# Attention scores from two fp32r parts in two row tiles of 64 rows, instead of three bf16 parts over 97 rows

## The edit

q and k are split into two fp32r parts, and three products of parts take the place of six: 48 rows, and with the mask and the maxima 52. Two heads stand side by side, one in rows 0 to 51, the other in rows 64 to 115, and each score product takes 49 or 52 rows of one half, as a row tile of 64 rows (`tile_position`). A use now holds one head and two query tiles, so both of its products lie in the same row tile, and the next use takes the other. `scores_T` puts its two heads into the two row tiles. Each stacking transfer is issued for one half of the rows; the bytes of a stacked q or k stay the same, with half the rows of twice the width. The rows of ones come from memsets on VectorE and GpSimd before the stacking, in place of transfers; the maxima of a unit go by two transfers instead of one. The middle part, with its subtraction and its cast, is gone. Stacking buffers for q are two instead of three.

```diff
-ROWS = 100
-ONE_ROW, MAX_ROW = 96, 97
+ROWS = 52
+ONE_ROW, MAX_ROW = 48, 49
+ROW_TILE = 64
+PAIRS = H // 2
...
-Q_PARTS = (0, 1, 2, 0, 1, 0)
-K_PARTS = (0, 0, 0, 1, 1, 2)
+Q_PARTS = (0, 0, 1)
+K_PARTS = (0, 1, 0)
...
-        mbias = sb("mbias", [1, NB, S], BF16)
+        mbias = sb("mbias", [1, NB, S], F32R)
         flagf = sb("flagf", [1, 1], F32)
         flag = sb("flag", [1, 1], I32)
-        nmax = sb("nmax", [P, 2, 4, QT], F32)
-        nmsp = sb("nmsp", [P, 2, 3, 4 * QT], BF16)
-        nmrest = sb("nmrest", [P, 2, 4 * QT], F32)
-        nmT = sb("nmT", [96, 2, P], BF16)
+        nmax = sb("nmax", [P, 2, 2, 2, QT], F32)
+        nmsp = sb("nmsp", [P, 2, 2, 3, 2 * QT], BF16)
+        nmrest = sb("nmrest", [P, 2, 2, 2 * QT], F32)
+        nmT = sb("nmT", [96, 2, P], F32R)
...
-            qst = view(r_qst, 0, [UNITS * 4, S], BF16)
-            r_split = sb1("r_split", [P, 7168], F32)
-            ksp = view(r_split, 0, [KC, 3, NB * KB], BF16)
-            rest = view(r_split, 1536, [2, BLK])
-            qsp = view(r_split, 2560, [3, 3, S], BF16)
-            numer = view(r_split, 4608, [S])
-            recips = view(r_split, 5632, [S])
-            denom = view(r_split, 6656, [HC * S // P])
-            kst = sb1("kst", [P, H, NB, KB], BF16)
+            qst = view(r_qst, 0, [NB * PAIRS, S])
+            r_split = sb1("r_split", [P, 6144], F32)
+            ksp = view(r_split, 0, [KC, 2, NB * KB], F32R)
+            qsp = view(r_split, 2048, [2, 2, S], F32R)
+            numer = view(r_split, 4096, [S])
+            recips = view(r_split, 5120, [S])
+            kst = sb1("kst", [P, PAIRS, NB, KB], F32)
...
-                USES.append(("scores", u, s_ // 2, s_ % 2))
+                USES.append(("scores", u, s_ // 4, s_ // 2 % 2, s_ % 2))
...
+            sp.wait_ge(k_ones, 1)
             for b in range(NB):
-                sp.dma_start(kst[ONE_ROW:ONE_ROW + 1, :, b, :],
-                             mbias[0:1, b:b + 1, S - KB:S].to_broadcast([1, H, KB])).then_inc(rows_dma, 16)
-
-            def stack_q(b, c, products):
+                for at in (0, ROW_TILE):
+                    sp.dma_start(kst[at + ONE_ROW:at + ONE_ROW + 1, :, b, :],
+                                 mbias[0:1, b:b + 1, S - KB:S].bitcast(F32).to_broadcast([1, PAIRS, KB])).then_inc(rows_dma, 16)
...
+            def stack_q(b, c):
                 sp.wait_ge(lo_done, SPLITS.index(("q", b, c, 1)) + 1)
-                for n in products:
-                    sp.dma_start(qst[n:ONE_ROW:PRODUCTS, H * b + HC * c:H * b + HC * (c + 1), :],
-                                 qsp[:, (2 * b + c) % 3, Q_PARTS[n], :]).then_inc(q_dma[2 * b + c], 16)
+                sp.wait_ge(k_ones, 2 * b + c + 1)
+                pairs = slice(PAIRS * b + 4 * c, PAIRS * b + 4 * (c + 1))
+                for n in range(PRODUCTS):
+                    for at in (0, ROW_TILE):
+                        sp.dma_start(qst[at + n:at + ONE_ROW:PRODUCTS, pairs, :],
+                                     qsp[at:at + ROW_TILE, c, Q_PARTS[n], :].bitcast(F32)).then_inc(q_dma[2 * b + c], 16)
...
-                sp.dma_start(qst[MAX_ROW:ROWS, 4 * u:4 * u + 4, :], nmT[:, u % 2, :]).then_inc(m_dma, 16)
+                for h in range(2):
+                    sp.dma_start(qst[ROW_TILE * h + MAX_ROW:ROW_TILE * h + ROWS, 2 * u:2 * u + 2, :],
+                                 nmT[48 * h:48 * (h + 1), u % 2, :].bitcast(F32)).then_inc(m_dma, 16)
...
-            def low_parts(n):
-                pool.wait_ge(mid_done, n + 1)
-                parts = parts_of(SPLITS[n])
-                nc.gpsimd.tensor_tensor(parts[:, 2, :], rest[:, n % 2, :], parts[:, 1, :], ALU.subtract).then_inc(lo_done, 1)
...
+            nc.gpsimd.memset(kst[:, :, :, :], 1.0).then_inc(k_ones, 1)
+            for n in range(1, 4):
+                nc.gpsimd.memset(qst[:, 4 * n:4 * (n + 1), :], 1.0).then_inc(k_ones, 1)
+            split(0)
...
+            def of_head(ap, at, rows, pair, cols):
+
+                return ap[at:at + rows, pair, cols].bitcast(F32R)
 
             def scores(bank, b, g, i, tile):
 
-                return nc.tensor.matmul(bank, at_head(qst[0:MAX_ROW, :, P * tile:P * (tile + 1)], 16 * b + 4 * g + i),
-                                        at_head(kst[0:MAX_ROW, :, b, :], 4 * g + i), start=True, stop=True)
+                at = ROW_TILE * (i % 2)
+                return nc.tensor.matmul(bank, of_head(qst, at, MAX_ROW, PAIRS * b + 2 * g + i // 2, slice(P * tile, P * (tile + 1))),
+                                        of_head(kst[:, :, b, :], at, MAX_ROW, 2 * g + i // 2, slice(0, KB)),
+                                        start=True, stop=True, tile_position=(at, 0))
...
             def scores_T(slot_, b, g, k):
 
                 half, pr, kt = chunk_of(k)
-                for i in range(2 * pr, 2 * pr + 2):
-                    last = nc.tensor.matmul(PS[:, 2 * slot_ + i % 2, :],
-                                            at_head(kst[0:ROWS, :, b, P * kt:P * (kt + 1)], 4 * g + i),
-                                            at_head(qst[0:ROWS, :, BLK * half:BLK * (half + 1)], 16 * b + 4 * g + i),
-                                            start=True, stop=True)
+                for i in range(2):
+                    at = ROW_TILE * i
+                    last = nc.tensor.matmul(PS[:, 2 * slot_ + i, :],
+                                            of_head(kst[:, :, b, :], at, ROWS, 2 * g + pr, slice(P * kt, P * (kt + 1))),
+                                            of_head(qst, at, ROWS, PAIRS * b + 2 * g + pr, slice(BLK * half, BLK * (half + 1))),
+                                            start=True, stop=True, tile_position=(at, 0))
                 return last
...
+                    for j in range(2):
+                        last = scores(PS[:, 4 + n % 3, KB * j:KB * (j + 1)], u // 4, u % 4, 2 * pr + h, 2 * qq + j)
...
+                if it[:3] == ("q", 1, 0):
                     act.wait_ge(q_half, N_Q)
                     act.wait_ge(q_dma[0], N_Q)
+                if it[:3] == ("q", 1, 1):
+                    act.wait_ge(q_dma[1], N_Q)
                 nc.scalar.copy(parts_of(it)[:, 0, :], PS[:, bank_of[it], :]).then_inc(hi_done, 1)
...
-            def middle_parts(n):
-                n = SPLITS.index(ITEMS[n])
-                act.wait_ge(rest_done, n + 1)
-                nc.scalar.copy(parts_of(SPLITS[n])[:, 1, :], rest[:, n % 2, :]).then_inc(mid_done, 1)
-
-            walk(item=lambda n, k: from_bank(n) if k == KC - 1 else None, split=middle_parts, sum=silu_exp)
+            walk(item=lambda n, k: from_bank(n) if k == KC - 1 else None, sum=silu_exp)
...
+            nc.vector.memset(qst[:, 0:4, :], 1.0).then_inc(q_ones, 1)
...
-            def rest_of(n):
+            def low_part(n):
                 it = SPLITS[n]
                 parts = parts_of(it)
                 dve.wait_ge(hi_done, n + 1)
-                if n >= 2:
-                    dve.wait_ge(lo_done, n - 1)
-                nc.vector.tensor_tensor(rest[:, n % 2, :], PS[:, bank_of[it], :], parts[:, 0, :],
-                                        ALU.subtract).then_inc(rest_done, 1)
-                if n < ITEMS_FIRST:
-                    dve.wait_ge(rest_done, n + 1)
-                    nc.vector.tensor_copy(parts[:, 1, :], rest[:, n % 2, :]).then_inc(mid_done, 1)
+                nc.vector.tensor_tensor(parts[:, 1, :], PS[:, bank_of[it], :], parts[:, 0, :],
+                                        ALU.subtract).then_inc(lo_done, 1)
...
-                    nc.vector.tensor_reduce(nmax[:, u % 2, 2 * pr:2 * pr + 2, qt],
+                    nc.vector.tensor_reduce(nmax[:, u % 2, h, pr, 2 * qq:2 * qq + 2],
...
-    qk = qkv[:, :2 * C].reshape(C, 2, KC, HC, D).transpose(0, 1, 2, 4, 3).reshape(C, 2 * C)
+    qk = qkv[:, :2 * C].reshape(C, 2, KC, HC // 2, 2, D).transpose(0, 1, 2, 4, 5, 3).reshape(C, 2 * C)
```

More of the change, by code:

```diff
@@ L124, in cond_block @@
         PS = ctx.enter_context(nc.psum_tensor("PS", [P, 8, BLK], F32))
+        denom = sb("denom", [P, HC * S // P], F32)
         warm = sb("warm", [P, 1], F32)
@@ L200, in cond_block @@
         dve_step = sem("dve_step")
-        g_x, g_proj, g_hi, g_mid, g_lo, g_kdma = (sem(n) for n in ("g_x", "g_proj", "g_hi", "g_mid", "g_lo", "g_kdma"))
+        g_x, g_proj, g_hi, g_lo, g_kdma = (sem(n) for n in ("g_x", "g_proj", "g_hi", "g_lo", "g_kdma"))
         g_mx, g_red, g_min = (sem(n) for n in ("g_mx", "g_red", "g_min"))
@@ L235, in cond_block @@
         LAST_PIECES = ((0, 2), (2, 3), (3, 4))
-        N_Q = len(Q_PARTS) * 16
-        G_KDMA = 16 * (KC * len(K_PARTS) + NB)
+        N_Q = 2 * len(Q_PARTS) * 16
+        N_K = 2 * len(K_PARTS) * 16
+        G_KDMA = 16 * 2 * (KC * len(K_PARTS) + NB)
         PRODUCTS = len(Q_PARTS)
@@ L245, in parts_of @@
             _, b, c, half = item
-            return qsp[:, (2 * b + c) % 3, :, half * BLK:(half + 1) * BLK]
+            return qsp[:, c, :, half * BLK:(half + 1) * BLK]
         USES = []
@@ L370, in general_pe @@
```

(116 more changed lines are left out.)

54 lines of the change are left out of this document (24 added, 30 removed).

## The program it belongs to

```python
def _attention(x, node_mask, qkv_w, proj_w, proj_b):
    q, k, v = ...                                   # (b, 16 heads, 1024, 16)
    scores = jnp.einsum('bhnd,bhmd->bhnm', q, k) * scale
    scores = jnp.where(mask, scores, -jnp.inf)      # True: the key is kept
    attn = jax.nn.softmax(scores, axis=-1)
    out = jnp.einsum('bhnm,bhmd->bhnd', attn, v)
    return out.transpose(0, 2, 1, 3).reshape(b, n, c) @ proj_w + proj_b
...
x = x + gate_msa * _modulate(_layernorm(attention(x)), shift_msa, scale_msa)
x = x + gate_mlp * _modulate(_layernorm(mlp(x)), shift_mlp, scale_mlp)
```

## The kernel as it stood

| | |
|---|---|
| time, median of 3 runs | 249.87 us (249.47 to 250.37) |
| the profiled execution | 250.09 us, its span 248.3 us |
| PE / DVE / ACT / POOL busy | 235.3 / 185.3 / 133.7 / 70.7 us |
| share of the span on the chain that ended last | PE 81%, DVE 10%, DMA 3%, issue 3%, ACT 2% |
| `scores` L909, 256 products of 256 columns | 45.8 us busy |
| `scores_T` L916, 128 products of 512 columns | 38.0 us busy |
| products with v L927 | 34.5 us busy |
| maxima, DVE L1347, 128 reductions | 80.8 us busy, 685 ns each |
| exponentials, ACT L1190, 64 | 62.6 us busy, 1025 ns each |

### Its profile

How to read it: one execution, slowest core, us unless ns; L and a number is a source line. 1 busy time by engine, 2 the same in 40 slices (tenths; PEclk the granted TensorE clock), 3 DMA queues, 4 the chain that set the end, 5 groups by cost and what they waited for, 6 DMA issues and landing times.

```text
span 248.3 us, 3737 instructions
## 1 busy us (share of the span) xinstructions
PE 235.3 (95%) x1318; PEld 146.3 (59%) x1318; DVE 185.3 (75%) x411; ACT 133.7 (54%) x186; POOL 70.7 (28%) x86
## 2 busy tenths in 40 slices
PE   6999997999999999999999999999999999999970
PEld 2447553344434343444435388888888888888870
DVE  3185998789878989889183259616869789799994
ACT  2143235377857789999764898105920393159100
POOL 0163143101030105664864002490101702131020
PEclk9999999799999999999999999999999999999995
DMA  6997987847692965770353054050000200020021
GB/s 177 299 231 190 247 159 172 255 124 220 225 300 88 289 186 243 155 202 5 107 138 110 1 157 110 0 169 3 0 0 4 84 0 0 3 84 0 30 102 48
DMA packets 20293, 30.53 MB, mean 123 GB/s; under 512 B 4117, under 2 KB 14253, under 8 KB 20142
## 3 DMA queue, kind: packets, MB, share of 16 engines
q1 hardware_dynamic: 19980, 30.17, 42.5%
q10 hardware_dynamic: 290, 0.07, 0.2%
HBM read 15.61 MB, written 6.43 MB: 89 GB/s over the span
## 4 chain that ended last, share of the span: by engine, by line
PE 81%; DVE 10%; DMA 3%; issue 3%; ACT 2%; POOL 0%; SPq 0%; ACTq 0%; POOLq 0%
PE PS L909 11%; PE PS L927 11%; PE PS L1084 11%; PE PS L916 10%; PE PS L1056 6%; PE PS L1058 6%; PE PS L1057 6%; PE PS L981 6%; PE PS L1087 5%; DVE nmax L1347 5%; PE PS L872 4%; DMA r_x<-in_xT 2%; ACT r_x L1190 2%; PE PS L859 1%; PE PS L876 1%
## 5 line engine op out<-in xcount | busy, mean ns | idle before, releaser
L1347 DVE TENSOR_REDUCE nmax<-PS 128x2 f32<-128x512 f32 x128 | 80.8, 685 | 12.3 <-PE PS L909 12.0
L1190 ACT ACTIVATE r_x<-PS 128x1024 f32<-128x1024 f32 x64 | 62.6, 1025 | 23.2 <-PE PS L916 22.5
L909 PE MATMUL PS<-kst,r_qst 97*128 97x256 bf16 x256 | 45.8, 277 | 1.5 <-DVE nmax L1347 1.5
L909 PEld LDWEIGHTS PS<-kst,r_qst 97*128 97x128 bf16 x256 | 21.2, 98 | 43.8 <-DVE nmax L1347 30.7
L1084 PE MATMUL PS<-w_parts,hidden_high 128*128 128x512 f32 x112 | 40.3, 400 | 0.0
L916 PE MATMUL PS<-r_qst,kst 100*128 100x512 bf16 x128 | 38.0, 384 | 0.8 <-DMA r_qst<-nmT 0.7
L1223 ACT ACTIVATE hidden<-PS,b1s 128x512 f32<-128x512 f32 x32 | 22.1, 689 | 28.5 <-PE PS L1058 26.1
L927 PE MATMUL PS<-r_x,vaug 128*32 128x512 f32 x256 | 34.5, 612 | 0.4 <-ACT r_x L1190 0.4
L754 POOL TENSOR_TENSOR nwt<-nwt,halves 128x4 f32<-128x4 f32 (+2 forms) x10 | 10.4, 1041 | 73.8 <-DVE nwt L1398 73.8
L1459 DVE TENSOR_TENSOR hidden_low<-hidden,hidden_high 128x512 fp32r<-128x512 f32 x32 | 23.3, 732 | 7.0 <-ACT hidden_high L1224 6.6
L1087 PE MATMUL PS<-w_parts,hidden_low 128*128 128x256 f32 x98 | 27.5, 281 | 0.0
(11 more groups left out here) (92 smaller groups left out, 321.3 us busy)
## 6 DMA issues: line engine op xcount, KB each, us to landing
r_qst<-r_split SPq DMA_DIRECT2D x18, 256.0 KB, 4.8
attention_rows<-r_ots SPq DMA_DIRECT2D x8, 512.0 KB, 2.9
r_x<-in_xT SPq DMA_DIRECT2D x4, 512.0 KB, 7.8
x_block<-in_x SPq DMA_DIRECT2D x4, 512.0 KB, 7.0
r_split<-attention_rows SPq DMA_DIRECT2D x4, 512.0 KB, 5.2
r_split<-reciprocals SPq DMA_DIRECT2D x4, 512.0 KB, 4.6
r_qst<-r_split SPq DMA_DIRECT2D x12, 128.0 KB, 3.2
kst<-r_split SPq DMA_DIRECT2D x12, 128.0 KB, 3.9
```

What stands on the lines that cost most here:

```text
L909: return nc.tensor.matmul(bank, at_head(qst[0:MAX_ROW, :, P * tile:P * (tile + 1)], 16 * b + 4 * g + i), at_head(kst[0:MAX_ROW, :, b, :], ...
L1190: nc.scalar.activation(probs[:, k % 4, :, :], PS[:, 2 * slot_:2 * slot_ + 2, :], ACT.Exp, scale=float(D) ** -0.5).then_inc(signal, 1)
L1347: nc.vector.tensor_reduce(nmax[:, u % 2, 2 * pr:2 * pr + 2, qt], PS[:, 4 + n % 3, :].rearrange("p (i t) -> p i t", i=2), AX.X, ALU.max, ne ...
```

## A guess before measuring

TensorE sets the attention stage's pace; with row tiles VectorE becomes the bound. Half its idle time (5 us) plus about 1 us in the tail, against 0.7 us for a second transfer: 5 us less, 245.0 us, range 240.5 to 251.5.

## Timing with the edit

The edit cost 2.9% of the run time.

The changed kernel took 257.37 us (256.65 to 257.99) against 250.05 us: a ratio of 1.0286, 95% interval 1.0241 to 1.0331. It is 7.3 us slower where 5 us less was forecast. One of the four executions of the changed kernel took 282.46 us at a mean granted clock of 0.889; such slow executions stand in no median or ratio here, and only the changed kernel and three of its variants had them.

What follows compares the result with a forecast made beforehand.

Steps and rivals of the forecast that it cites:

- the run-ahead stretch at no change: Stretch of the projections: their split gets shorter, but TensorE's fp32 projections and then VectorE set it, so no gain was counted.
- an extra 0.1 us behind each change from v's column tiles to the whole array: Pair of steps: four short score products take 0.54 us, 0.44 where no switch of array mode comes in.
- VectorE would give back half of its 10 us of idle time, 5 us: Attention stage, about 40 to 120 us: VectorE becomes the bound, idles about 10 us over 80, half comes back.
- row tiles overlap: Score products: long ones fall from 0.87 to about 0.45 us a pair, TensorE from 2.85 to about 2.3.
- The tail behind the steps: After the attention stage, to 141 us: about 1 us more gained.
- a ceiling by its busy time: Attention stage: with TensorE at about 2.3 us a pair, VectorE's idle time of about 10 us limits the gain.
- The second transfer of the maxima would cost 0.7 us: Path of the maxima: a second transfer, issued after the first, where it already takes 2.71 us once, costs 0.7 us.
- fp32r costs little: Score products: an fp32r product of 256 columns starts every 0.12 us, against 0.11 in bf16.
- The strongest way to the other side: Row tiles do not overlap, about 340 score products pay 0.01 us each, plus the second transfer: 254 us; slower 0.18.

## Review

### Why the prediction was wrong

**The measured outcome and its main cause.** The kernel went from 250.05 to 257.37 us because TensorE now changes between 64-row tiles and the whole array at every use of the run-ahead stretch. A use is two short score products, whose maxima VectorE takes; the run-ahead stretch, 22 to 40 us before, lies between the first use and the first transposed score. Nearly every use there is followed by a filler (a bf16 product of 384 columns whose result is not used) or a projection, both on 128 rows. A use and its filler rose from 0.39 to 0.70 us, so TensorE, not VectorE, set that stretch, and the first transposed score came 6.2 us later; the profile's span grew by 6.6 us. Two runs show it from both sides. With nothing changed in the old kernel but the filler put into a 64-row tile, so that it switches as often, filler and scores each took 0.11 us more, the stretch 21.5 us instead of 17.7, and the kernel 254.0 us. With the filler put into a row tile in the changed kernel, the two took 0.39 us again; with a third q buffer besides (without it, a copy waited for a transfer and held the maxima up), the first transposed score came 3.9 us earlier and the kernel took 254.3 us. The Trainium skill says in "TensorEngine Tiling (Array Packing)", section "Tiling Modes", that a change of tiling mode drains TensorE, while a change of tile does not. The traces agree, with 0.11 us at each change here for bf16 products. The pair of fp32r scores paid 0.21 us behind a change, and an fp32 projection in the old kernel 0.20 (1.06 us against 0.86). Both have weight loads of 0.19 us, bf16 products of 0.10. That a change lays the next weight load bare fits all three numbers, but no run tried it by itself.

**The step that failed first.** The prediction put the run-ahead stretch at no change, as TensorE's fp32 projections and then VectorE set it. It grew by 6.3 us, from 17.7 to 24.0. VectorE did set it before (5.00 of 5.00 us busy from 30 to 35 us), with 22 reductions and the splits. But TensorE had little room: with 0.31 us more for each of the 21 uses with a filler, about 6.5 us, it passed VectorE, which then had 3.56 of 5 us. The chain before showed an extra 0.1 us behind each change from v's column tiles to the whole array; the prediction named it and never counted how many such changes the row tiles would add.

**VectorE would give back half of its 10 us of idle time, 5 us.** It gave nothing: the stretch of the 64 steps, two steps to a pair, took 82.7 us against 82.2. That row tiles overlap was right; what they save TensorE was put too high, at 0.55 us a pair (2.85 to 2.3; the mean of four pairs before was 2.91). With each reduction reading half the keys, so that VectorE holds TensorE less, a pair takes 2.44 us against 2.84 in the old kernel with the same edit, and on the mean of four 2.54 against 2.86: 0.3 to 0.4 us. With whole reductions four pairs take 11.51 us, against 11.64 before and 10.16 with the halved ones. So of the 1.3 us that row tiles save in four pairs, 0.1 reached the time at full clock; half clock for about 7 us instead of 3.3 stands against it. The tail behind the steps, forecast to give 1 us, gave 0.1. VectorE is not full in this (17.53 of 20 us), so a ceiling by its busy time was the wrong measure. What bounds it reads on the chain as a loop through both engines. TensorE works in program order and has three banks for uses; it waits for a reduction, writes a use (0.49 us), must do the products with v (1.00 us), goes on with score products (0.49 us), and by then VectorE has emptied the banks, so the next reduction (0.70 us) starts late and TensorE waits for it again: 2.71 us from 95.83 to 98.54 us. Reductions of half the length shortened the loop; faster scores did not. More banks were not tried.

**The second transfer of the maxima would cost 0.7 us.** From the first one's issue to the first transposed score it took 3.65 us (42.32 to 45.97) against 2.76 (36.99 to 39.75): 0.9 us, about right.

**fp32r costs little.** As far as the runs show, right where nothing switches: with the filler in a row tile and the same loads, a use and its filler took 0.39 us, as in bf16, though the two can overlap there beside every second use. Behind a switch it cost the 0.10 us named above, so of the 0.31 us a use 0.21 to 0.22 is the switch as bf16 pays it, and the rest is fp32r's.

**The strongest way to the other side** was named as row tiles that do not overlap, at 254 us. The time was nearer than the forecast, but by luck, since its mechanism was not the one at work: they overlap, and the loss lay in a stretch that the prediction had set aside.

**What stays open.** With the filler in a row tile and a third q buffer, the kernel was still 4.4 us above before. Of this, 2.3 us lie in the run-ahead stretch (20.0 us against 17.7). An estimate comes to 2.5: 0.9 for the second transfer and about 0.2 for each of the eight projections, which here stand behind a change. The steps took 2.4 us more (84.6 against 82.2), and in them TensorE ran at 1.2 GHz for about 17 us instead of 3. What makes the lower clock set in and last was not separated. In the changed kernel and in both variants with the filler in a row tile it followed a moment in which TensorE waited for the maxima's transfer or for reductions, but the kernel before has such a wait too. With the third buffer alone, an execution of 274 us was at half clock from about 25 to 76 us, with TensorE busy for 50.3 of these 51 us and without a gap in the 3 us before.

### What to carry to other kernels

Before moving one kind of product into row or column tiles, list what TensorE does between those products, fillers that only keep the clock up included: each change of tiling cost 0.11 us ahead of bf16 products and about 0.2 ahead of fp32 and fp32r ones, and here that took a pair of short products with its filler from 0.39 to 0.70 us. Let a filler use the tiling of its neighbours. An engine's idle time is not a reserve to be divided: ask which loop of waits (banks, program order, a long block in between) leaves it idle, and whether the faster part lies on that loop.

### What the runs showed of the hardware

- Two row tiles run side by side. In the changed kernel, a short (L912) and a long (L921) score product start within 0.01 us of each other, into different banks:

```profile
90.48 0.38 PE L912 MATMUL PS<-kst,r_qst 49*128 49x256 f32 x1 [0.31 <-DVE nmax L1344]
90.48 0.18 PEld L921 LDWEIGHTS PS<-r_qst,kst 52*128 52x128 f32 x1
90.48 0.50 PE L921 MATMUL PS<-r_qst,kst 52*128 52x512 f32 x1
```

- A change between 64-row tiles and the whole array added 0.11 us ahead of bf16 products (weight load 0.10 us), 0.20 ahead of an fp32 projection and 0.21 ahead of a pair of fp32r products (weight loads 0.19 us).
- The granted clock was at half for 3.3 us (before), 7 us (changed kernel), 17 us (filler in a row tile, third buffer) with TensorE busy for 15.5 of 16 us, and 51 us (third buffer alone, one execution) with TensorE busy for 50.3 of them.
- GpSimd's memsets of q's rows (4.20 to 15.69 us) held up two short casts on VectorE that take 0.17 and 0.22 us before:

```profile
4.20 11.49 POOL L720 MEMSET r_qst<- 128x4096 f32 x3
...
12.57 3.15 DVE L1292 CAST maskc<-mask 128x16 f32<-128x16 uint8 x1
12.64 3.14 DVE L1293 CAST identb<-identf 128x128 bf16<-128x128 f32 x1
```

They end within 0.1 us of the memsets' end. Two subtractions on VectorE that read a PSUM bank (8.71 and 11.96 us) took 0.68 and 0.69 us while the memsets ran, as they do without them. The Trainium skill, "SBUF — State Buffer", section "SBUF: two separate sides", describes a port pair that GpSimd and some VectorE operations can only hold in turn; the trace agrees. It cost nothing here: the first use came at 21.98 us, against 22.05.
